# Graph layer and slice attention on one core: blocks of adj turned by TensorE, columns held for four row blocks, strided VectorE transposes, normalisation on ScalarE

## The edit

- In rows 0 to 4 the blocks up to the diagonal, or those from block `by_columns(K)` on, are read naturally ("P" pieces, 56 of them, from SyncE's queue). TensorE turns them: 32 transposes of 128 x 128 for a unit, 28 units, their 8 banks copied to the turned buffer by ScalarE and VectorE in turn. C pieces: 104 in the first phase, 96 in the second.
- In row blocks 0 to 3 the block right of the diagonal is turned as well and held until its degrees are known (two buffers; the second takes the place of the weights, which are now loaded from row 5 on). Its 8 units are not read again in the second phase, which has 48 units.
- The turned columns stand in natural order, so VectorE's transposes of C pieces read and write with a stride of 8 elements; the sums of `finish_sums` are written in order.
- The normalised tile of the slice part is made on ScalarE (one activation with scale and bias); the stores of the slice weights are issued by SyncE.

```diff
-HELD = ()
+HELD = (0, 1, 2, 3)
+LEAD = 6
+LAG = 1
...
+def by_columns(K):
+    return (0, 0, 0, 2, 3, 6, 7, 8)[K]
...
+class TensorOrder:
+    def __init__(self):
+        self.items, self.waiting, self.m, self.flips = [], [], 0, 0
+    def matmul(self, u, w):
+        self.items.append(("matmul", u, w))
+        if w == NW - 1:
+            u.m, u.end = self.m, len(self.items)
+            self.m += 1
+    def contract(self):
+        u = self.waiting.pop(0)
+        for w in range(NW):
+            self.matmul(u, w)
+    def free(self, u):
+        while u is not None and u.m is None:
+            self.contract()
+    def flip(self, u):
+        u.flip0 = self.flips
+        self.flips += GROUPS
+        now = self.waiting.pop(0) if self.waiting else None
+        w = 0
+        for i in range(GROUPS):
+            self.items.append(("flip", u, i))
+            if now is not None and i >= 1:
+                self.matmul(now, w)
+                w += 1
+        if now is not None:
+            self.matmul(now, w)
+    def degrees(self, K):
+        self.items.append(("degrees", K, len(self.items)))
...
-        skip = K + 1 if K in HELD else K
         last = K + 1 if K in HELD else K
-        sums = [("N", h, r, J) for J in range(skip + 1, blocks) for h in range(2) for r in range(2)]
+        sums = [("N", h, r, J) for J in range(last + 1, blocks) for h in range(2) for r in range(2)]
         below = [("C", h, J) for J in range(K) for h in range(2)]
         keep = [("H", h, K + 1) for h in range(2)] if K in HELD else []
-        row, diagonal = [], []
-        for item in sums[:2] + spread(below + keep, sums[2:]) + [("C", h, K) for h in range(2)]:
+        row, diagonal, held = [], [], []
...
+            u = Unit(K, h, J, J == 0, J == last, (2 * K + h) % 4, "C" if J < by_columns(K) else "P")
             row.append(ring.unit(u))
             if kind == "H":
-                u.buf = ("held", h)
-                held.setdefault(K, []).append(u)
+                take(u, ("held", K % 2, h))
+                held.append(u)
             else:
-                u.buf = ("turned", seq % TURNED)
+                take(u, ("turned", seq % TURNED))
                 seq += 1
-                if J == K:
-                    diagonal.append(u)
-                else:
-                    order.append(u)
-            u.buf_before = buf_user.get(u.buf)
-            buf_user[u.buf] = u
+            order.free(u.buf_before)
+            if u.kind == "P":
+                order.flip(u)
+            if J < K:
+                order.waiting.append(u)
+                order.waiting += carried
+                carried = []
+            elif J == K:
+                diagonal.append(u)
+            if u.kind == "C":
+                while len(order.waiting) > 1:
+                    order.contract()
...
-        kept = store[:, 5 * NW * D:5 * NW * D + 2 * NW * HB].rearrange("p (h w n) -> p h w n", h=2, w=NW)
+        late = sb("late", [P, 2 * NW * HB])
+        kept = [ap.rearrange("p (h w n) -> p h w n", h=2, w=NW)
+                for ap in (store[:, 6 * NW * D:6 * NW * D + 2 * NW * HB], late[:, :])]
...
-        in_wT = sb("in_wT", [P, INNER // P, PROJ])
-        hy_outT = sb("hy_outT", [P, INNER // P, INNER])
-        W_fxT = sb("W_fxT", [P, INNER])
-        out_wT = sb("out_wT", [P, INNER // P, D])
-        fcD_T = sb("fcD_T", [P, INNER // P, H])
+        def of_late(at, *shape):
+            ap = late[:, at:at + shape[0] * (shape[1] if len(shape) > 1 else 1)]
+            return ap.rearrange("p (a b) -> p a b", a=shape[0]) if len(shape) > 1 else ap
+        KT = INNER // P
+        in_wT = of_late(0, KT, PROJ)
...
+        def flip_copy(u, i):
+            r, w = i // (GROUPS // 2), 2 * (i % (GROUPS // 2))
+            bank = flip_bank(u.flip0 + i)
+            return columns(u)[:, w:w + 2, r * PR:(r + 1) * PR], bank[:, :].rearrange("p (w n) -> p w n", w=2)
...
-                for a in (0, 2, 1, 3):
-                    at = K * BK + a * WC
-                    sp.dma_start(sup[Q * a:Q * (a + 1), K * NW:(K + 1) * NW, :],
-                                 x[at:at + WC, :].rearrange("(w q) d -> q w d", q=Q)).then_inc(xp_landed[K % 2], 16)
+                sp.dma_start(sup[:, K * NW:(K + 1) * NW, :],
+                             x[K * BK:(K + 1) * BK, :].rearrange("(p w) d -> p w d", w=NW)).then_inc(xp_landed[K % 2], 16)
...
+            def store_sw(q):
+                wait_step(sp, sw_done, "weights", q)
+                sp.dma_start(sw_dram[q * P:(q + 1) * P, :], sw[:, q % 2, :]).then_inc(sw_out[q % 2], 16)
...
+            def flip(u, i):
+                g = u.flip0 + i
+                p = u.pieces[i // (GROUPS // 2)]
+                if i % (GROUPS // 2) == 0:
+                    pe.wait_ge(a_in[p.slot], p.landed)
+                    if p.J == p.K:
+                        pe.wait_ge(diag_done, 4 * p.K + 2 * p.h + p.r + 1)
+                if g >= 3:
+                    pe.wait_ge((copied_a, copied_v)[(g - 3) % 2], (g - 3) // 2 + 1)
+                elif g == 2:
+                    pe.wait_ge(c_copied, 1)
+                w0 = 2 * (i % (GROUPS // 2))
+                for w in range(2):
+                    for t in range(2):
+                        src = raw[:, p.slot, t * BK:(t + 1) * BK].rearrange("p (c w) -> p w c", w=NW)[:, w0 + w, :]
+                        at = (2 * w + t) * P
+                        ins = pe.transpose(flip_bank(g)[:, at:at + P], src, ident[:, :])
+                ins.then_inc(flipped, 1)
...
+            flips = flips_of(0)
+            def copy_flip():
+                _, u, i = flips.pop(0)
+                if u.flip0 + i == 0:
+                    wait_step(act, set_v, "wlo")
+                act.wait_ge(flipped, u.flip0 + i + 1)
+                to, bank = flip_copy(u, i)
+                act.activation(to, bank, ACT.Copy).then_inc(copied_a, 1)
+            def copy_flips(now):
+                for more in (4, 0):
+                    if len(flips) > more and flips[more][1].pieces[flips[more][2] // (GROUPS // 2)].n + LAG <= now:
+                        copy_flip()
...
+            def normalised(q):
+                if q < TILES:
+                    act.wait_ge(shift_done, q // T4 + 1)
+                    if q >= XN:
+                        act.wait_ge(tt_done, q - XN + 1)
+                    act.activation(xn[:, q % XN, :], x1[:, q, :], ACT.Identity, scale=rstd[:, q:q + 1],
+                                   bias=shift[:, q:q + 1]).then_inc(xa_done, 1)
...
+            def copy_flip():
+                _, u, i = flips.pop(0)
+                dve.wait_ge(flipped, u.flip0 + i + 1)
+                to, bank = flip_copy(u, i)
+                dve.tensor_copy(to, bank).then_inc(copied_v, 1)
...
-                dve.transpose(columns(u)[:, :, p.r * PR:(p.r + 1) * PR].rearrange("p w (u q) -> p u w q", q=Q),
-                              raw[:, p.slot, :].rearrange("p (u w q) -> p u w q", u=UP, q=Q)).then_inc(piece_v, 1)
+                dve.transpose(columns(u)[:, :, p.r * PR:(p.r + 1) * PR].rearrange("p w (q u) -> p u w q", u=UP),
+                              raw[:, p.slot, :].rearrange("p (u q w) -> p u w q", u=UP, w=NW)).then_inc(piece_v, 1)
...
-                    for to, new, had in zip(natural(row_st[:, :]), streamed(acc[(f + 2) % 4][:, :]), streamed(rows[:, f, :])):
-                        ins = dve.tensor_tensor(to, new, had, ALU.add)
+                    ins = dve.tensor_tensor(row_st[:, :], acc[(f + 2) % 4][:, :], rows[:, f, :], ALU.add)
...
+            def finish_shift(f):
+                own = slice(f * T4, (f + 1) * T4)
+                dve.wait_ge(rstd_done, f + 1)
+                dve.scalar_tensor_tensor(shift[:, own], mvx[:, own, 0], -1.0, rstd[:, own], ALU.mult, ALU.mult)\
+                    .then_inc(shift_done, 1)
...
-                q = k + 1
-                if 0 <= q < TILES:
-                    dve.wait_ge(rstd_done, q // T4 + 1)
-                    if q >= XN:
-                        dve.wait_ge(tt_done, q - XN + 1)
-                    src, mean, inv = normed(q)
-                    dve.tensor_scalar(xn[:, q % XN, :], src, mean, inv, ALU.subtract, ALU.mult).then_inc(xa_done, 1)
...
-                r0 = p.K * BK + p.h * HB + 32 * p.r
+                    pool.wait_ge(piece_v, p.prev.n + 1)
+                    if p.prev.n < n1:
+                        pool.wait_ge(piece_a, p.prev.n + 1)
+                    if p.prev.kind == "P":
+                        pool.wait_ge(flipped, piece_flipped(p.prev))
+                r0 = p.K * BK + p.h * HB + p.r * PR
...
-                    src = bass.AP(at.tensor, at.offset, [[64 * N, 8], [N, 32], [1, WC]])
+                    src = bass.AP(at.tensor, at.offset, [[32 * N, 8], [N, 32], [1, WC]])
```

More of the change, by code:

```diff
@@ L91, in unit, with take @@
     def unit(self, u):
-        pieces = [self.piece("C", u.K, u.h, r, u.J, u) for r in range(2)]
-        u.ready = pieces[-1].n + 1
-        return u, pieces
```

(139 more changed lines are left out.)

281 lines of the change are left out of this document (128 added, 153 removed).

## The program it belongs to

```python
def gnn(x, adj, W):                      # x is layernorm(x)
    A_hat = adj + eye(N)
    d = sum(A_hat, axis=1) ** -0.5
    return relu((d[:, None] * A_hat * d[None, :]) @ (x @ W.T))

def slices(x, ...):                      # x is layernorm(x)
    fx, xm = x @ W_fx.T + b_fx, x @ W_x.T + b_x           # 8 heads of 64
    sw = softmax((xm @ W_slice.T + b_slice) / temp)       # 64 slices per head
    st = einsum('nc,ng->gc', fx, sw) / (sw.sum(n) + 1e-5) # per head
    ot = hydra(st)                                        # 64 tokens, small
    return einsum('gc,ng->nc', ot, sw) @ out_w.T + out_b

x = x + gnn(layernorm(x), adj, W)
x = x + slices(layernorm(x), ...)
```

## The kernel as it stood

| what | value |
|---|---|
| time, median of 3 | 1655.82 us |
| profiled execution, time / span | 1655.15 us / 1653.0 us |
| busy: PE, VectorE, ScalarE, GpSimd | 1219.0, 1189.4, 679.2, 946.2 us |
| DMA | 438.68 MB, mean 265 GB/s; adj by GpSimd's queue 1024 issues, by SyncE's 112 |
| chain that ended last | PE 38%, DVE 22%, DMA 22%, POOL 10% |
| product matmul, 128 x 512 (L608) | 2048 times, mean 618 ns, median 592 ns |
| row sum on VectorE, N piece (L959) / C piece (L973) | 1208 ns / 942 ns |
| row sum on ScalarE, N piece (L825) / group of a C piece (L831) | 1025 ns / 371 ns, and 187 ns to read the sum |
| normalisation of a tile on VectorE (L1173) | 64 times, mean 742 ns |
| GpSimd issue of a load of adj (L1383) | mean 716 ns |

### Its profile

The page is one execution under the profiler, slowest core; times in us unless marked ns, Lnnn a source line. Parts: engine busy times, 40 slices in busy tenths (PEclk is TensorE's granted clock), DMA queues, the critical chain, the costliest instruction groups (busy, mean ns, idle before and its releaser), DMA issues.

```text
span 1653.0 us, 13935 instructions
## 1 busy us (share of the span) xinstructions
PE 1219.0 (74%) x3170; PEld 589.4 (36%) x3170; DVE 1189.4 (72%) x1702; ACT 679.2 (41%) x2897; POOL 946.2 (57%) x1266
## 2 busy tenths in 40 slices
PE   1005243477587598598899789898898989896698
PEld 1002021233233243343344344444444444442454
DVE  4566575766867888798699579786868768675644
ACT  2444444544544555455555013433333333335111
POOL 1022312434536465577487558999999899875001
PEclk9998667778799699799899899999999999998589
DMA  8999999999999999999799768887888788794455
GB/s 281 410 313 327 328 316 317 312 300 339 316 293 321 304 294 312 293 290 292 211 292 292 220 196 240 245 248 238 267 251 247 231 250 251 224 265 118 91 134 146
DMA packets 240435, 438.68 MB, mean 265 GB/s; under 512 B 88264, under 2 KB 138568, under 8 KB 240352
## 3 DMA queue, kind: packets, MB, share of 16 engines
q0 software_dynamic: 153472, 288.45, 59.5%
q1 hardware_dynamic: 86880, 149.35, 27.5%
HBM read 415.69 MB, written 20.97 MB: 264 GB/s over the span
## 4 chain that ended last, share of the span: by engine, by line
PE 38%; DVE 22%; DMA 22%; POOL 10%; issue 5%; ACT 2%; SPq 1%; DVEq 0%; ACTq 0%; POOLq 0%
PE acc L608 25%; DMA raw<-in_adj 22%; DVE turned L953 9%; POOL raw L1383 8%; PE acc L808 4%; DVE part_c L973 3%; PE bank_ab L695 3%; DVE part_n L959 2%; DVE raw L969 1%; DVE store L992 1%; ACT bank_ab L831 1%; PE bank_c L688 1%; PE bank_c L690 1%; PE bank_c L689 1%; DVE turned L1157 1%
## 5 line engine op out<-in xcount | busy, mean ns | idle before, releaser
L1383 POOL DMA_DIRECT2D raw<-in_adj x1024 | 726.4, 716 | 506.9 <-DVE part_n L959 232.3
L608 PE MATMUL acc<-turned,store 128*128 128x512 f32 x2048 | 942.4, 618 | 91.0 <-DVE turned L953 79.8
L953 DVE STREAM_TRANSPOSE turned<-raw 128x2048 f32<-128x2048 f32 x256 | 583.9, 2297 | 135.4 <-PE acc L608 128.9
L608 PEld LDWEIGHTS acc<-turned,store 128*128 128x128 f32 x2048 | 405.6, 200 | 605.7 <-issue 522.8
L831 ACT ACTIVATE bank_ab<-raw 128x256 f32<-128x256 f32 x576 | 213.9, 371 | 266.6 <-DMA raw<-in_adj 183.2
L885 ACT ACTIVATE turned<-turned,neg_mx 128x64 f32<-128x64 f32 x512 | 170.6, 336 | 190.0 <-POOL turned L1429 189.6
L973 DVE TENSOR_REDUCE part_c<-raw 128x3 f32<-128x768 f32 x144 | 135.6, 942 | 92.4 <-DMA raw<-in_adj 91.3
L959 DVE TENSOR_REDUCE part_n<-raw 128x1 f32<-128x1024 f32 x112 | 132.2, 1208 | 76.5 <-DMA raw<-in_adj 76.5
L825 ACT ACTIVATE bank_ab<-raw 128x1024 f32<-128x1024 f32 x112 | 114.8, 1025 | 93.0 <-DMA raw<-in_adj 88.5
L638 PE MATMUL bank_d<-mid,row_st 128*128 128x4 f32 x32 | 8.1, 359 | 178.7 <-DVE nat L1023 178.7
L831 ACT ACTIVATION_READ_ACCUMULATOR bank_ab<-raw 128x1 f32 x576 | 107.5, 187 | 0.0
(11 more groups left out here) (220 smaller groups left out, 926.3 us busy)
## 6 DMA issues: line engine op xcount, KB each, us to landing
raw<-in_adj POOLq DMA_DIRECT2D x1024, 256.0 KB, 6.3
raw<-in_adj SPq DMA_DIRECT2D x112, 1024.0 KB, 9.6
raw<-sw_dram SPq DMA_DIRECT2D x64, 256.0 KB, 6.9
sw_dram<-turned POOLq DMA_DIRECT2D x56, 256.0 KB, 4.6
store<-in_x SPq DMA_DIRECT2D x32, 128.0 KB, 5.8
x_in<-in_x SPq DMA_DIRECT2D x16, 256.0 KB, 4.3
out_x<-turned POOLq DMA_DIRECT2D x16, 256.0 KB, 4.4
x_in<-in_L_ffn_hy_in_w SPq DMA_DIRECT2D x9, 256.0 KB, 4.8
```

The lines of the kernel that those rows point to most:

```text
L608: ins = pe.matmul(acc[b][:, :], sup[:, u.J * NW + w, :], columns(u)[:, w, :], start=(u.first and w == 0), stop=(u.last and w == NW - 1), s ...
L953: dve.transpose(columns(u)[:, :, p.r * PR:(p.r + 1) * PR].rearrange("p w (u q) -> p u w q", q=Q), raw[:, p.slot, :].rearrange("p (u w q) - ...
L1383: pool.dma_start(raw[Q * a:Q * (a + 1), p.slot, :], src).then_inc(g_in[p.slot], 16)
```

## Forecast, written ahead of the run

DMA was taken to set the pace until 830 us, VectorE close behind, then TensorE; rows 5 to 7 would become VectorE-bound. Sum: 1656 - 45 - 38 + 96 + 5 = 1674 us, range 1575 to 1750.

## On the chip

Run time went up by 13.3%.

The changed kernel takes 1874.09 us, the median of 4 runs (1873.53 to 1881.69); the kernel before 1655.82 us (1652.62 to 1656.65). The ratio is 1.133, 95% interval 1.130 to 1.137: 218 us slower, and 124 us above the range.

What follows compares the result with a forecast made beforehand.

Steps and rivals of the forecast that it cites:

- Strides make a transpose longer: VectorE's remaining column-piece transposes, stride of 8 elements: 0.7 ns more per element, 3.7 us added to 2297 ns with the copy.
- The fear that the prices of reading and writing add up: VectorE's transposes: if read and write strides add up, one takes 5.2 us and the kernel ends above 1750 us.
- the second phase stays below TensorE's 590 us, some waits aside, for which I take 5 us: Second phase: 96 transposes at 3.7 us plus 150 us of other VectorE work fit under TensorE's time; 5 us lost.
- 96 us expected from the strides: Rows 5 to 7 become bound by VectorE, 4.65 us per column piece: row 7 takes 149 us; about 96 us lost.
- The gain in rows 0 to 4, 45 us: 56 pieces load naturally at 343 instead of about 310 GB/s, with less ScalarE and VectorE work; transposes fit TensorE's idle time.
- The gain of 38 us in the second phase from 8 fewer units: Second phase: 8 of 56 units gone, 64 matmuls of about 0.6 us off the full TensorE, 38 us gained.
- Fewer issues on GpSimd: Second phase: GpSimd loses 120 issues; no time was assigned to this.

## Afterwards

### Why the prediction was wrong

The forecast was slower, 1674 us, and the kernel took 1874.09 us. The direction was right; the size was far off, and a large part of the cause was not seen. In what follows the first phase reads all row blocks and ends with the last scaling of x; the second takes the remaining products and the tiles of the slice part, up to the first matmul of the output. The main cause of the measured 218 us is shown by undoing it: with the transposes of VectorE reading and writing 32 elements in a row the kernel took 1752.58 us (122 us less), and with the rows of the gathered pieces also taken as before, in runs 64 rows apart instead of 256 in a row, it took 1671.37 us (81 us less again). These two access patterns make 203 of the 218 us, undone in this order; all the rest of the change (TensorE's turning, held columns, normalisation on ScalarE) costs 15 us. How the 203 us divide depends on the order, as the rows were put back only after the strides.

- **Strides make a transpose longer: right.** Forecast was 3.7 us, from a reduction that takes 369 ns read with a stride and 276 ns in order. The transposes took 3905 ns instead of 2297 ns. The fear that the prices of reading and writing add up fell: with strided reads alone a transpose takes 3867 ns. The Trainium skill, "SBUF — State Buffer", under "Door 1: The DMA port swizzle", says that SBUF is accessed in lines of 16 bytes and that each access to another line pays a penalty, so that fp32 can be strided by up to 4 elements freely. The trace agrees that a stride of 8 elements (32 bytes) has a penalty, 0.79 ns per element; no run here has a transpose with a stride of 2 to 4.

- **Where the strides cost time: the failed step is "the second phase stays below TensorE's 590 us, some waits aside, for which I take 5 us".** I compared the sums of busy time of two engines. With strides in the second phase only, that phase took 745.5 us; with all transposes in order 657.0 us: 88 us, not 5 (17 of the 88 are TensorE's own instructions, which ran at a mean granted clock of 0.85 instead of 0.88; the rest is idle time). The work of VectorE that TensorE needs stands in the same queue: in one stretch of the trace a 0.25 us subtraction for a slice tile waits behind 7.6 us of transposes, TensorE idles 6.75 us, and then VectorE waits 7.56 us for a buffer. Over the phase, TensorE's waits for that subtraction before a tile's first matmul came to 129.7 us in the changed kernel and 71.7 us with the transposes in order. Put in the kernel before, the strides alone cost 95 us in this phase.

- **Rows 5 to 7: 96 us expected from the strides, as VectorE becomes the limit there.** With fast gathers that was near: put alone in the kernel before, the strides made these rows 98 us longer (454 instead of 356 us), and rows 0 to 4 another 39 us. (Row 7 took 125 us before the change, though, not about 110.) The changed kernel lost only 34 us to them in the first phase (1052.9 against 1019.1 us). The likely reason is that the slower gathers held these rows up already; that was not tested by itself. That the strides cost 122 us in all, against 101 forecast, is luck: too little in the second phase and too much in the first nearly cancel.

- **The gathers: not in the sum at all, the second failed step.** I took the loads of column pieces to be the same as before, as the bytes and sizes are the same. The diff changes their source from eight runs of 32 rows that lie 64 rows apart to 256 rows in a row. GpSimd's queue then needs 4.1 instead of 3.4 us per MB. Put alone in the kernel before, these two lines made it 1782.73 us, 126 us slower, all but 2 us of it in the first phase, where the DMA engines are full (share 1.03 at 249 GB/s, against 1.01 at 291). Undone in the changed kernel, after the strides, they gave back 81 us.

- **The gain in rows 0 to 4, 45 us: mis-sized.** With both patterns undone it is 25 us (row 4 ends at 541 instead of 566 us): rows 0 and 1 end 27 us earlier (at 203 instead of 230 us) and rows 2 to 4 take as long as before. Loads arrive at 351 and 374 GB/s in the first 200 us, where the kernel before had 343 and 320. Between 200 and 500 us it is the same 314 GB/s as before, at a DMA share of 0.89 instead of 0.97, and TensorE is busy for 260.8 us where it was for 175.9: the DMA engines no longer set the pace alone, but what does is not shown. Beside the turning, TensorE also has the products of the held columns there, which the sum took out of the second phase and put nowhere.

- **Rows 5 to 7 grow for another reason too.** With both patterns undone they take 398 instead of 356 us, which the sum did not have. They load 107.4 instead of 101.3 MB, 3.4 MB of it weights that the change moved there; at the 285 GB/s of the kernel before, 6 MB are an estimated 21 us. The rest goes with a lower rate, 270 GB/s at a DMA share of 0.93 instead of 0.99, and was not isolated.

- **The gain of 38 us in the second phase from 8 fewer units: nothing came.** With both patterns undone the phase takes 656.4 us with 48 units, and 658.4 us with 56 before. I took TensorE at 95 of 100 us for the limit. With the units gone it is busy for 88 of 100 us and the phase keeps its length. Why is open, as two things differ in that run. TensorE's mean granted clock over the phase is 0.88 instead of 0.92, and it is busy for only 32 us less. And it waits longer for the slice tiles: 71 instead of 53 us before their first matmul, for VectorE. There are still 64 tiles, but their chain has changed, as ScalarE now normalises them between other steps. No run isolates either. The size was also miscounted: a unit's 8 products are 16 matmuls in the trace and take 7.03 us, so 8 units are 56 us of TensorE, not 64 times 0.6 us.

- **Fewer issues on GpSimd.** The sum gave them no time. GpSimd's busy time fell from 946 to 648 us; 106 us of that come from the new row pattern, whose gathers are issued in 587 instead of 719 ns (with the rows put back it was busy for 754 us). What 224 fewer gathers and 56 fewer stores are worth by themselves was not run.

### What to carry to other kernels

Read every changed address pattern as a change in its own right, also where bytes, sizes and counts stay the same: in the kernel before, two lines of strides on the source of a gather cost 126 us alone, and the order of elements in a transpose 230 us. An engine that is three quarters busy is not free when others wait behind its instructions in order: ask what is queued behind the instruction that gets longer, instead of comparing sums of busy time. And a gain counted on an engine at 95% is only a guess as long as the chain that feeds it and its clock may take it back: with a seventh of its products removed the phase was as long as before. Work that leaves one phase has to be entered in the other.

### What the runs showed of the hardware

- A 32 x 32 block transpose of 128 x 2048 fp32 takes 2.30 us read in order and 3.87 us read with a stride of 32 bytes; a strided write on top adds 0.04 us.
- Gathers of 1 KB row parts at a row pitch of 32 KB: 256 rows in a row into 32 partitions take 4.1 us per MB over 16 engines, eight runs of 32 rows that lie 64 rows apart 3.4 us. That holds in both kernels: the 4 KB packets take 264 ns and 266 to 271 ns with the one, 212 ns and 214 ns with the other. The faster pattern has more packets (a 16-byte one beside each of 4 KB) and a longer issue on GpSimd (716 to 719 instead of 587 to 589 ns). The Trainium skill, "DMA: Bandwidth & Descriptors", under "Latency and other measured facts", tells that copies between tensors in HBM ran at 164 GB/s with a row pitch of 2 MiB per partition and at 103 with 4 MiB, where a padded pitch gave 214, and calls the cause an inference. No run here varies the row pitch, so none shows that rule. Here the order of the rows moves the rate; whether it is the rows read together or the way the transfer is cut stays open, as both changed together.
- An fp32 product of 128 x 512 of the program is two matmuls in the trace, listed with 592 ns each but following each other at 0.43 us where 16 take 7.03 us.
- Strides cost 230 us and the new rows 126 us alone in the kernel before, and 203 us together in the changed kernel. The changed kernel has fewer such pieces (200 and 256), so the three numbers do not show by themselves that the two slow-downs overlap.
